# Tridiagonalisation of a 512 x 512 matrix: length, picked entry and reciprocal of a panel's first step issued ahead of the panel update, and its row sums waiting for single tiles

## The chip, the cores and the metric

The kernel runs on one core of a Trainium2 chip. The metric is device time in microseconds (us) for one execution of the whole program, median over runs. Before the change it is 4766.4 us (three runs, 4763.2 to 4768.65).

## The reference

Four graph layers, each followed by a residual and a layer norm. The change concerns the third alone, the eigendecomposition of a symmetric 512 x 512 matrix:

```python
deg = jnp.sum(A, axis=0) + jnp.sum(A, axis=1) - jnp.diagonal(A)
d_inv_sqrt = jnp.where(deg > 0, jax.lax.rsqrt(deg), 0.0)
L = jnp.diag(deg) - A
L_norm = d_inv_sqrt[:, None] * L * d_inv_sqrt[None, :]
_, U = jnp.linalg.eigh(L_norm)
agg = jnp.einsum('mn,bnd->bmd', U.T, features)
```

The kernel finds U by tridiagonalising L_norm with Householder reflections, bisecting the tridiagonal matrix for its eigenvalues and building vectors from them. All is fp32.

## The kernel before

**The matrix.** `X` holds the 512 x 512 matrix as four tiles (T = 4) of 128 rows by 512 columns. `steps()` yields 510 steps n = 1 to 510; step n removes one column. `ph = n // 128` is the first tile that is still alive, so 4, 3, 2 and then 1 tiles are live. `by_rows(ph)` is true while at least two are, that is up to n = 383.

**Panels.** Reflections are collected in `PW` (up to 32 pairs of vectors v and w) and applied to `X` in one go. `last` marks the final step of a panel (n = 31, 63, ..., 479, and 510); `k` is the position in the panel and k = 0 is its first step (n = 32, 64, ...; `new` in the code). Up to n + 1 = 352 the step after a panel end is a `by_rows` step: 11 panel ends, at n = 31 to 351, three that update four tiles (next step 32, 64, 96), four that update three (128, 160, 192, 224) and four that update two (256, 288, 320, 352).

**One step with by_rows.** The new column `a` lands in `PW[:, :, 0, 0]` (VectorE, line 534, semaphore `h_a`). From then on each engine walks its own list in program order; semaphores alone tie them:

- ScalarE squares the column and sums it per partition into `AC` (line 276, `h_sq`), later takes the root of the length (278), copies the picked entry (280), copies the row sums out of PSUM (282, `rowsum`), copies `v_col` (287) and builds the entry of v at the diagonal (289) once GpSimd has the norm (`h_nb`).
- TensorE multiplies the two vectors `lows` with `X` (line 331, "row sums", `h_rows`: for each row tile `kt` one matmul for each column tile `g`, into four 32-partition groups of one bank); then come three small products: `ones` with `AC` (the length, into `early`), `eye` with the column (the picked entry, into `apex`), and again `ones` with `AC` (into `pick[:, 256:]`, for the reciprocal). Line 203, `matmul_wide`, records all three, and the dot products below too. In a step with k > 0 the corrections by the panel's vectors follow. Then line 351 (entries of X at column n) and line 355 (row sums turned into a column, waits for `rowsum` from ScalarE), `keep_warm` (line 314: products whose result nobody reads, 256, 320, 512 and 512 columns for 4, 3, 2 and 1 live tiles), and the dot products (203), which wait for `QX` from VectorE and `v_col` from ScalarE.
- VectorE takes the reciprocal `RA` (478, waits `h_t`), at k = 0 copies `QX` (507), takes the inverses (465), works out `x_low` (519, 523) and, after the dot products, writes the next column (534).
- GpSimd turns root, picked entry and `RA` into the norm and its denominator (222 to 231).

**A panel end.** After the last column, TensorE transposes the panel in two halves (line 397; ScalarE copies the first out of PSUM, line 305, and VectorE the second, line 548), multiplies it out tile by tile (403, `h_up`), and VectorE subtracts each product from its tile of `X` (551, `h_X`). fp32 matmuls show as two records each. The step that follows begins with its row sums, behind one wait for all tiles:

```python
if new:
    e.wait_ge(h_X, updates(blk))
```

In the timeline a step with k = 0 therefore reads 397, 403, 551, 331, 203 (three products), 351, 355, 314, 203 (dot products), 534.

Of the kernel before, what the change touches and what calls it, by code (L numbers as in the profile page):

```python
# [22 lines left out]
P = 128  # L23
N = 512
T = N // P
# [40 lines left out]
def program(nc, ins, out):  # L66
    ctx = ExitStack()
    with ctx:
# [203 lines left out]
        def house_scalar(e):  # L272
            for j, n, ph, k, par, last, blk in steps():
                if by_rows(ph):
                    e.wait_ge(h_a, n)
                    e.activation(squares[:, ph:T], PW[:, ph:T, 0, 0], ACT.Square, accum_out=AC).then_inc(h_sq, 1)  # L276
                    e.wait_ge(h_dot, n)
                    e.activation(ROOT, early[:, 0:1], ACT.Sqrt, bias=tiny[:, :]).then_inc(h_root, 1)
                    e.wait_ge(h_al, n)
                    e.activation(ALS, apex[:, 0:1], ACT.Copy).then_inc(h_root, 1)  # L280
                    e.wait_ge(h_rows, n)
# [29 lines left out]
        def keep_warm(e, count):  # L311

            for width in count:
                e.matmul(bank[7][:, 0:width], ones[:, :], below[:, 0, 0:width], start=True, stop=True)  # L314

        def house_tensor(e):
            for j, n, ph, k, par, last, blk in steps():
# [3 lines left out]
                if by_rows(ph):  # L321
# [3 lines left out]
                    else:  # L325
                        e.wait_ge(h_a, 1)
                    if new:
                        e.wait_ge(h_X, updates(blk))
                    for kt in live:
                        for g in live:  # L330
                            mm = e.matmul(rows[32 * (g - ph):32 * (g - ph) + 2, 0:P], lows[:, kt, :],  # L331
                                          X[:, kt, g * P:(g + 1) * P], start=(kt == ph), stop=(kt == T - 1))
                    mm.then_inc(h_rows, 1)
                    e.wait_ge(h_a, n)
                    e.wait_ge(h_e, n)
                    e.wait_ge(h_sq, n)
                    matmul_wide(e, early, ones[:, :], AC, start=True, stop=True).then_inc(h_dot, 1)
                    matmul_wide(e, apex, eye[:, ph, n:n + 1].to_broadcast([P, P]), PW[:, ph, 0, 0:1],
                                start=True, stop=True).then_inc(h_al, 1)
                    if k:  # L340
# [3 lines left out]
                                    start=True, stop=True)  # L344
                    matmul_wide(e, pick[:, 256:], ones[:, :], AC, start=True, stop=True).then_inc(h_t, 1)
                    if k:
# [42 lines left out]
                if last:  # L389
# [4 lines left out]
                    for u in range(2):  # L394
                        for t in live:
                            for c in range(2):
                                mm = e.matmul(lbank[u][NBLK * (c ^ u):NBLK * (c ^ u) + NBLK, t * P:(t + 1) * P],
                                              PW[:, t, c, 1:1 + NBLK], ident[:, :], start=True, stop=True)
                        mm.then_inc(h_lt, 1)
                    e.wait_ge(h_lca, blk + 1)  # L400
                    e.wait_ge(h_lcv, blk + 1)
# [12 lines left out]
        def house_vector(e):  # L414
# [52 lines left out]
            for j, n, ph, k, par, last, blk in steps():  # L467
# [8 lines left out]
                if by_rows(ph):  # L476
                    e.wait_ge(h_t, turned(n) - (k > 0))
                    e.reciprocal(RA, pick[:, 256:257]).then_inc(h_off, 1)  # L478
                    if k:
# [65 lines left out]
                if last:  # L545
                    at = ph_next(n)
                    e.wait_ge(h_lt, 2 * blk + 2)
                    e.tensor_copy(lrow[:, 1, at * P:], lbank[1][0:2 * NBLK, at * P:]).then_inc(h_lcv, 1)
                    for t in range(at, T):
                        e.wait_ge(h_up, updates(blk) + t - at + 1)  # L550
                        e.tensor_tensor(X[:, t, at * P:], X[:, t, at * P:], ubank[t][:, at * P:], ALU.subtract).then_inc(h_X, 1)  # L551
# [1545 lines left out]
```

## Time and profile before

| | |
|---|---|
| median of the runs | 4766.4 us |
| the profiled execution, whole | 4773.34 us |
| its span on the core | 4771.4 us |
| its mean granted TensorE clock | 0.909 of full |
| TensorE matmul busy | 3835.7 us (80%) |
| VectorE busy | 3088.5 us (65%) |
| ScalarE busy | 1245.8 us (26%) |
| GpSimd busy | 1308.8 us (27%) |
| tridiagonalisation, first to last column | about 321 to 2601 us |

How to read it: the profile is one execution. Engines are called PE (TensorE matmul), PEld (its weight load), DVE (VectorE), ACT (ScalarE) and POOL (GpSimd). A timeline line gives start, duration, engine, source line and operation; the bracket at its end is how long the engine had been idle and what released it ("issue" is time for which the profile names no releaser). A row with xN is N instructions run together. Ends of matmuls are modelled, so a following one can start before the end shown. Granted clock 1.00 is full speed.

### The profile page before, as it was taken

To read this page: it belongs to the slowest core of one execution; us is meant where nothing else is said; L and a number is where in the kernel's file an instruction comes from. 1 tells how busy PE (TensorE), PEld (TensorE's weight loads), DVE (VectorE), ACT (ScalarE), POOL (GpSimd) and SP (SyncE) were. 2 spreads that over 40 slices of the span, in tenths; PEclk is the share of its full clock that TensorE was granted. 3 is DMA by queue.
4 is the path that set the end of the run, shared out by engine and by line. 5 is a ranking of instruction groups with operands and counts; after the bars stand their busy time and mean duration, and the time that the engine had idled before them with its cause. 6 is when DMAs were issued, how large, how long until landed. Compare 5 with 4: busy or idle time off the path is not lost. (4 is left out here: it accounts for less than half of the span.)

```text
span 4771.4 us, 88918 instructions
## 1 busy us (share of the span) xinstructions
PE 3835.7 (80%) x27514; PEld 2563.1 (54%) x27514; DVE 3088.5 (65%) x12822; ACT 1245.8 (26%) x4316; POOL 1308.8 (27%) x5439
## 2 busy tenths in 40 slices
PE   6549999999999999999999998999600036778887
PEld 2238888877777766666655444454300023545554
DVE  4555555555555555556777996999999962335555
ACT  1212222222222223323332221222100001136666
POOL 0015555555666666664333000000000000000000
PEclk8869999999999999999999999999855558988998
DMA  1000000000000000000000000000000000000000
GB/s 37 26 22 2 2 2 2 2 2 2 2 2 2 2 2 2 2 1 2 1 1 1 0 0 0 0 0 0 0 0 0 0 8 4 0 2 10 5 8 14
DMA packets 29914, 20.24 MB, mean 4 GB/s; under 512 B 2672, under 2 KB 28784, under 8 KB 29552
## 3 DMA queue, kind: packets, MB, share of 16 engines
q1 hardware_dynamic: 29552, 15.80, 1.1%
q8 instruction: 180, 2.95, 0.3%
q14 instruction: 182, 1.49, 0.1%
HBM read 11.61 MB, written 4.19 MB: 3 GB/s over the span
## 5 line engine op out<-in xcount | busy, mean ns | idle before, releaser
L314 PE MATMUL bank<-below,ones 128*128 128x320 f32 (+2 forms) x1274 | 516.6, 487 | 0.0
L203 PEld LDWEIGHTS bank<-QX,v_col 128*128 128x128 f32 x2550 | 322.4, 189 | 312.9 <-DVE QX L504 294.5
L908 PE MATMUL bank<-junk,fm 128*128 128x512 f32 x1024 | 460.3, 592 | 0.0
L203 PE MATMUL bank<-PW 128*128 128x128 f32 (+13 forms) x2978 | 437.2, 281 | 1.2 <-DVE PW L534 0.4
L203 PE MATMUL bank<-QX,v_col 128*128 128x128 f32 x2550 | 411.9, 291 | 21.1 <-ACT v_col L289 6.3
L203 PEld LDWEIGHTS bank<-PW 128*128 128x128 f32 x2978 | 381.6, 190 | 48.6 <-DVE PW L534 44.2
L203 PE MATMUL bank<-sc,ones 128*128 128x128 f32 x1532 | 333.4, 300 | 33.6 <-ACT arena L276 23.3
L2006 PE MATMUL bank<-stats,ones 128*128 128x1 f32 x2 | 0.6, 348 | 443.7 <-DVE stats L1314 443.7
L331 PE MATMUL bank<-X,arena 128*2 128x128 f32 x7392 | 320.3, 274 | 21.6 <-DVE X L551 8.0
L908 PEld LDWEIGHTS bank<-junk,fm 128*128 128x128 f32 x1024 | 194.6, 190 | 244.9 <-issue 244.9
L478 DVE RECIPROCAL sc<-bank 128x1 f32<-128x1 f32 x383 | 64.4, 168 | 395.0 <-PE bank L203 395.0
L203 PEld LDWEIGHTS bank<-sc,ones 128*128 128x128 f32 x1532 | 231.9, 191 | 130.2 <-issue 73.9
L203 PE MATMUL bank<-PW,eye 128*128 128x128 f32 (+7 forms) x1754 | 276.5, 273 | 0.0
L1507 POOL COPY xs<-XN 128x512 f32 x16 | 9.3, 612 | 973.1 <-DVEq L1550 787.9
L289 ACT ACTIVATE v_col<-eye,PW,NG 128x1 f32<-128x1 f32 x383 | 148.1, 387 | 425.2 <-POOL NG L229 425.2
L331 PEld LDWEIGHTS bank<-X,arena 128*2 128x2 f32 x7392 | 193.2, 84 | 95.8 <-DVE arena L523 31.6
L2006 PEld LDWEIGHTS bank<-stats,ones 128*128 128x128 f32 x2 | 0.5, 313 | 443.8 <-issue 443.8
L203 PEld LDWEIGHTS bank<-PW,eye 128*128 128x128 f32 x1754 | 237.6, 191 | 0.0
L276 ACT ACTIVATE arena<-PW 128x4 f32<-128x4 f32 (+2 forms) x383 | 79.0, 206 | 581.9 <-DVE PW L534 574.6
L250 POOL TENSOR_TENSOR sc<-PW 128x1 f32<-128x1 f32 x510 | 97.6, 191 | 476.7 <-DVE PW L540 476.7
L880 ACT ACTIVATE fm<-bank 128x512 f32<-128x512 f32 x128 | 76.5, 597 | 576.7 <-PE bank L908 576.7
L483 DVE TENSOR_TENSOR arena<-bank,PW 128x48 f32<-128x48 f32 (+45 forms) x742 | 182.9, 247 | 38.6 <-PE bank L203 32.5
(485 smaller groups left out, 8656.1 us busy)
## 6 DMA issues: line engine op xcount, KB each, us to landing
xs<-in_x SPq DMA_DIRECT2D x32, 256.0 KB, 2.9
out_dram<-arena SPq DMA_DIRECT2D x16, 256.0 KB, 2.3
adj<-in_adj SPq DMA_DIRECT2D x1, 1024.0 KB, 5.8
junk<-in_level_masks SPq DMA_DIRECT2D x1, 896.0 KB, 4.4
arena<-in_L_gnn_alpha_train SPq DMA_DIRECT2D x1, 256.0 KB, 2.9
arena<-in_L_gnn_b SPq DMA_DIRECT2D x4, 64.0 KB, 5.8
arena<-in_L_gnn_W SPq DMA_DIRECT2D x1, 192.0 KB, 2.2
w1raw<-in_L_gnn_W SPq DMA_DIRECT2D x1, 128.0 KB, 4.9
```

The lines of the kernel that those rows point to most:

```text
L203: return e.matmul(o, weights, m, **kw)
L250: e.tensor_tensor(MD, PW[:, ph, 0, 1 + k:2 + k], PW[:, ph, 1, 1 + k:2 + k], ALU.mult).then_inc(h_d, 1)
L276: e.activation(squares[:, ph:T], PW[:, ph:T, 0, 0], ACT.Square, accum_out=AC).then_inc(h_sq, 1)
L289: e.activation(v_col[:, ph:ph + 1], eye[:, ph, n:n + 1], ACT.Identity, scale=nEp[:, n:n + 1], bias=PW[:, ph, 0, 0:1]).then_inc(h_qs, 1)
L314: e.matmul(bank[7][:, 0:width], ones[:, :], below[:, 0, 0:width], start=True, stop=True)
L331: mm = e.matmul(rows[32 * (g - ph):32 * (g - ph) + 2, 0:P], lows[:, kt, :], X[:, kt, g * P:(g + 1) * P], start=(kt == ph), stop=(kt == T - 1))
L478: e.reciprocal(RA, pick[:, 256:257]).then_inc(h_off, 1)
L483: e.tensor_tensor(both[:, x].rearrange("p t c k -> p c t k"), (half(0, k), apart(k))[x][:, :, 1:1 + k].unsqueeze(2).to_broadcast([P, 2, li ...
L880: e.activation(hT[:, k, :], bank[4 + k][:, :], ACT.Copy).then_inc(d_h, 1)
L908: mm = e.matmul(bank[4 + k][:, :], hN[:, k, t, :], BT[:, t, :], start=False, stop=(t == T - 1))
L1507: e.tensor_copy(xs2[u], XN[:, b, :, :]).then_inc(e_x, 1)
L2006: e.matmul(bc[:, 0:1], ones[:, :], stats[:, 0:1], start=True, stop=True).then_inc(s_lm, 1)
```

## The change

The three small products of a panel's first step move out of their place behind the row sums. Two new helpers, `lengths` and `square_for_inverse`, issue them. Within a panel they stand where they stood. At a panel end whose next step is `by_rows`, TensorE issues them for step n + 1 between the transposes (397) and the panel product (403); the length and the picked entry then go to `bank[1]`, and ScalarE reads them there, waiting for the picked entry before it takes the root. VectorE takes the reciprocal of step n + 1 between its copy of the transposed panel (548) and the first subtraction (551). And the row sums of a panel's first step wait for `X` tile by tile, just ahead of the products of each row tile.

```diff
--- before.py
+++ after.py
@@ -274,10 +274,13 @@
                 if by_rows(ph):
                     e.wait_ge(h_a, n)
                     e.activation(squares[:, ph:T], PW[:, ph:T, 0, 0], ACT.Square, accum_out=AC).then_inc(h_sq, 1)
+                    new = k == 0 and n > 1
                     e.wait_ge(h_dot, n)
-                    e.activation(ROOT, early[:, 0:1], ACT.Sqrt, bias=tiny[:, :]).then_inc(h_root, 1)
+                    if new:
+                        e.wait_ge(h_al, n)
+                    e.activation(ROOT, (bank[1] if new else early)[:, 0:1], ACT.Sqrt, bias=tiny[:, :]).then_inc(h_root, 1)
                     e.wait_ge(h_al, n)
-                    e.activation(ALS, apex[:, 0:1], ACT.Copy).then_inc(h_root, 1)
+                    e.activation(ALS, bank[1][:, 256:257] if new else apex[:, 0:1], ACT.Copy).then_inc(h_root, 1)
                     e.wait_ge(h_rows, n)
                     e.activation(rowsum, rows[:, 0:P], ACT.Copy).then_inc(h_qs, 1)
                     if n > 1:
@@ -313,6 +316,19 @@
             for width in count:
                 e.matmul(bank[7][:, 0:width], ones[:, :], below[:, 0, 0:width], start=True, stop=True)
 
+        def lengths(e, n, at, first):
+
+            e.wait_ge(h_a, n)
+            e.wait_ge(h_e, n)
+            e.wait_ge(h_sq, n)
+            matmul_wide(e, at, ones[:, :], AC, start=True, stop=True).then_inc(h_dot, 1)
+            matmul_wide(e, first, eye[:, n // P, n:n + 1].to_broadcast([P, P]), PW[:, n // P, 0, 0:1],
+                        start=True, stop=True).then_inc(h_al, 1)
+
+        def square_for_inverse(e):
+
+            matmul_wide(e, pick[:, 256:], ones[:, :], AC, start=True, stop=True).then_inc(h_t, 1)
+
         def house_tensor(e):
             for j, n, ph, k, par, last, blk in steps():
                 live = range(ph, T)
@@ -324,25 +340,22 @@
                         e.wait_ge(h_am, 2 * j)
                     else:
                         e.wait_ge(h_a, 1)
-                    if new:
-                        e.wait_ge(h_X, updates(blk))
                     for kt in live:
+                        if new:
+                            e.wait_ge(h_X, updates(blk) + kt + 1 - T)
                         for g in live:
                             mm = e.matmul(rows[32 * (g - ph):32 * (g - ph) + 2, 0:P], lows[:, kt, :],
                                           X[:, kt, g * P:(g + 1) * P], start=(kt == ph), stop=(kt == T - 1))
                     mm.then_inc(h_rows, 1)
-                    e.wait_ge(h_a, n)
-                    e.wait_ge(h_e, n)
-                    e.wait_ge(h_sq, n)
-                    matmul_wide(e, early, ones[:, :], AC, start=True, stop=True).then_inc(h_dot, 1)
-                    matmul_wide(e, apex, eye[:, ph, n:n + 1].to_broadcast([P, P]), PW[:, ph, 0, 0:1],
-                                start=True, stop=True).then_inc(h_al, 1)
+                    if not new:
+                        lengths(e, n, early, apex)
                     if k:
                         e.wait_ge(h_w, j)
                         e.wait_ge(h_v, j)
                         matmul_wide(e, pick, eye[:, ph, n:n + 1].to_broadcast([P, P]), PW[:, ph, :, 0:1 + k],
                                     start=True, stop=True)
-                    matmul_wide(e, pick[:, 256:], ones[:, :], AC, start=True, stop=True).then_inc(h_t, 1)
+                    if not new:
+                        square_for_inverse(e)
                     if k:
                         for t in live:
                             mm = matmul_wide(e, bank[1], a_of(t), PW[:, t, :, 0:1 + k], start=(t == ph), stop=(t == T - 1))
@@ -397,6 +410,9 @@
                                 mm = e.matmul(lbank[u][NBLK * (c ^ u):NBLK * (c ^ u) + NBLK, t * P:(t + 1) * P],
                                               PW[:, t, c, 1:1 + NBLK], ident[:, :], start=True, stop=True)
                         mm.then_inc(h_lt, 1)
+                    if by_rows((n + 1) // P):
+                        lengths(e, n + 1, bank[1], bank[1][:, 256:])
+                        square_for_inverse(e)
                     e.wait_ge(h_lca, blk + 1)
                     e.wait_ge(h_lcv, blk + 1)
                     for t in live:
@@ -474,8 +490,9 @@
                 alpha = pick[:, 1:2]
 
                 if by_rows(ph):
-                    e.wait_ge(h_t, turned(n) - (k > 0))
-                    e.reciprocal(RA, pick[:, 256:257]).then_inc(h_off, 1)
+                    if k or n == 1:
+                        e.wait_ge(h_t, turned(n) - (k > 0))
+                        e.reciprocal(RA, pick[:, 256:257]).then_inc(h_off, 1)
                     if k:
                         for x in (1, 0):
                             if x == 0:
@@ -546,6 +563,9 @@
                     at = ph_next(n)
                     e.wait_ge(h_lt, 2 * blk + 2)
                     e.tensor_copy(lrow[:, 1, at * P:], lbank[1][0:2 * NBLK, at * P:]).then_inc(h_lcv, 1)
+                    if by_rows((n + 1) // P):
+                        e.wait_ge(h_t, turned(n + 1))
+                        e.reciprocal(RA, pick[:, 256:257]).then_inc(h_off, 1)
                     for t in range(at, T):
                         e.wait_ge(h_up, updates(blk) + t - at + 1)
                         e.tensor_tensor(X[:, t, at * P:], X[:, t, at * P:], ubank[t][:, at * P:], ALU.subtract).then_inc(h_X, 1)
```

## Rows read from the trace of the kernel before

**Rows 1.** Page of the run before, section 2: granted TensorE clock in 40 slices.

```profile
PEclk8869999999999999999999999999855558988998
```

**Rows 2.** Windows view (columns: us, busy us of each engine, granted clock), tridiagonalisation.

```profile
318.00:2604.00 2286.00, 2189.72 (x19602) 1662.24 (x19601) 1353.25 (x7392) 650.06 (x3075) 1263.51 (x5373) 1.00 0.01 2
```

**Rows 3.** Timeline (start us, us, engine, line), four-tile panel end, about 476 to 489.

```profile
477.98 0.19 ACT L276 ACTIVATION_READ_ACCUMULATOR arena<-PW 128x1 f32 x1
...
479.06 0.29 PEld L403 LDWEIGHTS bank<-arena 64*128 64x128 f32 x2 [1.12 <-issue]
...
480.22 0.69 DVE L551 TENSOR_TENSOR X<-X,bank 128x512 f32<-128x512 f32 x1 [1.28 <-PE bank L403]
...
482.80 0.69 DVE L551 TENSOR_TENSOR X<-X,bank 128x512 f32<-128x512 f32 x1 [0.17 <-PE bank L403]
...
483.63 1.05 PE L331 MATMUL bank<-X,arena 128*2 128x128 f32 x32 [0.87 <-DVE X L551]
484.62 0.30 PEld L203 LDWEIGHTS bank<-sc,ones 128*128 128x128 f32 x2 [0.22 <-issue]
...
484.83 0.30 PEld L203 LDWEIGHTS bank<-PW,eye 128*128 128x128 f32 x2
...
485.44 0.27 ACT L282 ACTIVATE arena<-bank 128x128 f32<-128x128 f32 x1
...
485.81 0.44 PE L355 MATMUL bank<-arena 128*128 128x128 f32 x2
...
486.09 0.59 PE L314 MATMUL bank<-below,ones 128*128 128x256 f32 x2
...
486.29 0.17 DVE L507 COPY QX<-bank 128x8 f32<-128x8 f32 x1 [0.53 <-PE bank L355]
...
487.51 1.13 PE L203 MATMUL bank<-QX,v_col 128*128 128x128 f32 x8 [0.83 <-ACT v_col L289]
...
488.78 0.23 DVE L534 SCALAR_TENSOR_TENSOR PW<-arena,bank 128x4 f32<-128x4 f32 x1 [0.45 <-PE bank L203]
```

**Rows 4.** Timeline, a three-tile panel end, about 1303 to 1313.

```profile
1304.43 0.19 ACT L276 ACTIVATION_READ_ACCUMULATOR arena<-PW 128x1 f32 x1
...
1305.27 1.58 PEld L403 LDWEIGHTS bank<-arena 64*128 64x128 f32 x6 [0.99 <-ACT arena L305]
...
1308.21 0.83 PE L331 MATMUL bank<-X,arena 128*2 128x128 f32 x18 [0.74 <-DVE X L551]
...
1309.79 0.27 ACT L282 ACTIVATE arena<-bank 128x128 f32<-128x128 f32 x1
...
1310.11 0.49 PE L355 MATMUL bank<-arena 128*128 128x126 f32 x2
...
1310.44 0.70 PE L314 MATMUL bank<-below,ones 128*128 128x320 f32 x2
...
1311.86 0.91 PE L203 MATMUL bank<-QX,v_col 128*128 128x128 f32 x6 [0.72 <-ACT v_col L289]
```

**Rows 5.** Timeline, a two-tile panel end, about 1608 to 1616.

```profile
1608.96 0.19 ACT L276 ACTIVATION_READ_ACCUMULATOR arena<-PW 128x1 f32 x1
...
1609.56 0.73 PEld L403 LDWEIGHTS bank<-arena 64*128 64x128 f32 x4 [0.86 <-ACT arena L305]
...
1611.30 0.60 PE L331 MATMUL bank<-X,arena 128*2 128x128 f32 x8 [0.60 <-DVE X L551]
...
1614.72 0.68 PE L203 MATMUL bank<-QX,v_col 128*128 128x128 f32 x4 [0.40 <-ACT v_col L289]
...
1615.54 0.23 DVE L534 SCALAR_TENSOR_TENSOR PW<-arena,bank 128x2 f32<-128x2 f32 x1
```

**Rows 6.** Windows view, from the last update to the next column.

```profile
656.43:663.00 6.57, 5.74 (x60) 4.62 (x64) 1.07 (x7) 1.08 (x5) 2.25 (x9) 0.74 0.00 0
...
1308.07:1312.90 4.83, 3.97 (x42) 2.95 (x45) 1.05 (x6) 1.04 (x5) 2.26 (x9) 1.00 0.00 2
2038.27:2043.43 5.16, 5.02 (x28) 3.71 (x30) 1.04 (x7) 1.08 (x5) 2.27 (x9) 0.67 0.00 0
```


## Prediction

> **What bounds the kernel now.** I read the page first, for the stage, then the windows view for its length, then the timeline of three panel ends, one of each width. The page's clock line shows full speed for most of the first six tenths [rows 1]; the stage of the change lies in there, from 318 to 2604 us: 2286 us, with PE busy 2189.72 and a granted clock that rounds to 1.00 [rows 2]. PE busy is no bound here, since it holds padding that nobody reads: the timeline shows every engine waiting in turn, a chain of short steps through semaphores. So I price the change on that chain, and only at the 11 panel ends that it touches (three of four tiles, four of three, four of two).
>
> A panel end has three parts. The *front* runs from the last column to the first subtraction; in it PE waits for copies and starts the panel product at 479.06. The *updates* are four subtractions from 480.22, the last ending at 482.80 + 0.69 = 483.49. They start 0.86 us apart ((482.80 - 480.22) / 3) and last 0.69, so the panel product, two records for each tile, sets their pace: 0.43 us for a record of 512 columns, 0.84 ns a column. The *tail* runs from 483.49 to the next column at 488.78: 5.29 us. In it the row sums start 0.14 us behind the last subtraction and take 1.05, three small products follow at 484.62, then the norm is worked out, and the dot products start at 487.51, released by `v_col` from ScalarE, hence by the norm. The row sums' own branch (copy 485.44, turning product 485.81, `QX` 486.29 to 486.46) had been ready for 1.05 us [rows 3]. The norm is thus the bound of the tail, and it depends on the last column alone, known before its squares are read out at 477.98: that is what the change takes out.
>
> **Tail, four tiles.** From the last subtraction (U): row sums start at U + 0.14 as before. Of their 32 records only the 8 of the last tile are left. 32 take 1.05 us and 8 of the narrow end take 0.60 [rows 3, 5], but there two column groups run together and here four; I take 0.025 us for a record ((1.05 - 0.27) / 31, with 0.27 for a record alone, an estimate from the 0.44 that the two of 485.81 take), so 24 fewer save 0.60 and the sums end at U + 0.59. The 24 others fit between the end of the panel product, about 482.8, and 483.49. Behind the sums ScalarE copies them at U + 0.63, the turning product follows 0.37 later (485.44 to 485.81) at U + 1.00, the padding 0.28 behind it (486.09) at U + 1.28. Two things now limit the dot products: `QX`, 0.48 + 0.17 behind the turning product and 0.05 for the wait, U + 1.70; and the padding, 2 x 256 columns at 0.84 ns = 0.43, U + 1.71. From dot products to column it is 1.27 (487.51 to 488.78) [rows 3]. Tail 2.98 instead of 5.29: 2.31 saved.
>
> **Tail, three tiles.** U = 1308.07, tail 4.83 [rows 6]. Sums at U + 0.14, 6 records of 18 left: 0.83 - 12 x 0.033 = 0.43 to 0.45, end U + 0.59; copy U + 0.63, turning product 0.32 later U + 0.95, padding 0.33 later U + 1.28, lasting 2 x 320 x 0.84 ns = 0.54: dot products at U + 1.82, and 1312.90 - 1311.86 = 1.04 to the column [rows 4, 6]: 2.86. Saved: 1.97. The padding is now what ends last, by 0.1 us over `QX`.
>
> **Tail, two tiles.** U = 1611.15 (the row sums start 0.15 later, at 1611.30), column at 1615.54: 4.39. 4 records of 8 left save 0.17, end U + 0.58; copy 0.62, turning product 0.94, padding 1.27, and 2 x 512 columns last 0.86: dot products at U + 2.13, 0.82 to the column [rows 5]: 2.95. Saved: 1.44. Here the padding hides 0.4 us that the change would give otherwise.
>
> Tails together: 3 x 2.31 + 4 x 1.97 + 4 x 1.44 = 20.6 us.
>
> **Front: what is added.** PE gets three products, six records, ahead of the panel product, and waits for ScalarE's squares, which stand behind ScalarE's copy of the panel. They are read out at 477.98 + 0.19 = 478.17, and PE starts about 0.11 behind ScalarE (485.44 + 0.27 to 485.81). Two pairs of weight loads start 0.21 to 0.22 apart (484.62, 484.83) [rows 3], so three keep PE for 0.66. The switch from the row sums (two columns of weights) to these products shows 0.22 us of idle with "issue" beside it [rows 3]; if switching to the panel product (64 rows of weights) costs the last load's 0.30 to its end and that 0.22, the block is 0.44 + 0.30 + 0.22 = 0.96. The bounds are 0.66 and 0.96; I take 0.96, since the idle shows at every such change of form. Four tiles: 478.28 + 0.96 = 479.24 against 479.06, 0.18 late (0 at the low end). Three: squares 1304.62, + 0.11 + 0.96 = 1305.69 against 1305.27 [rows 4], 0.42 (0.12). Two: 1609.15 + 0.11 + 0.96 = 1610.22 against 1609.56 [rows 5], 0.66 (0.36). Sum 3 x 0.18 + 4 x 0.42 + 4 x 0.66 = 4.9 us; low end 1.9.
>
> The Trainium skill bears on this choice, and against the change: TensorEngine Tiling (Array Packing), section Tiling Modes, says that a change of tiling mode (not just of tile) drains the engine. At a panel end the change adds one such switch in front of the panel product, where PE used to come idle anyway. Without the rule the fronts would cost 1.9 us, with it 4.9; the 0.22 us idle agrees with it.
>
> **Edits at nothing.** VectorE's reciprocal is as short as the `QX` copy, 0.17 us [rows 3], and its input is there about 0.9 us after the products' start: 479.2, 1610.2; VectorE would idle there for the panel product until 480.4 and 1610.96. If that cover went, 0.17 an end. The norm: products to dot products took 2.89 us (484.62 to 487.51), plus 0.22 for the root that now waits for the second product: ready at 481.4 (four) and 1612.4 (two) where the dot products want it at 485.4 and 1613.9. The three more waits on PE stand where it waits for VectorE anyway. GpSimd now works out the norm while VectorE subtracts, which the trace never shows together: for four tiles it is over before the last subtraction, for two it isn't. Bounds: 0 to one GpSimd instruction's length, about 0.3 us, at the four narrow ends (1.2); I take 0.
>
> **Clock.** Of the 11 tails, four ran partly at the lower of the two clock levels (1.2 instead of 2.4 GHz): granted 0.74 over the first of them, 0.67 over the last [rows 6]. They were longer than the same tail at full clock by 6.57 - 5.29 = 1.28 and 5.16 - 4.39 = 0.77, the two between by about the mean: 4.1 us. PE had just had idle time on both sides of the panel product; the change fills both. Bounds: all 4.1 us go, or none. I take half, 2.0.
>
> **Sum.** 20.6 - 4.9 + 2.0 = 17.7 us. The stage ends in a barrier of all engines and what follows waits for it, so all of it reaches the end. The profiled execution took 4773.34 us, would take 4755.6; it is 6.9 above the median of the runs, a difference that I take to be outside the change. From the median: 4766.4 - 17.7 = **4748.7 us**.
>
> **Rivals.**
> *The clock recovers fully and the switch costs nothing:* 20.6 - 1.9 + 4.1 = 22.8, 4743.6 us. For: the low clock comes only behind update stretches with idle beside them. Against: the 0.22 us idle. 0.12.
> *The waits for single tiles bring nothing* (row sums of one tile don't overlap the next subtraction, or the change doesn't do there what it says): 3 x 0.60 + 4 x 0.39 + 4 x 0.17 = 4.0 less, 13.7, 4752.7 us. Against: PE is free from the end of the panel product. 0.08.
> *The panel product waits for the products' full length:* three times the 0.44 that two such records last (485.81) [rows 3], plus 0.22, would be 1.54 for the block, 0.58 more an end, 6.4; gain 11.3, and 9.3 with no clock gain: 4757.1, at the edge of what can be told. The padding, too, could sit longer than the columns say. Against: starts 0.22 apart. 0.11.
> *Slower: the clock falls inside the panel ends.* If at each of the 11 the new mix of short waits and products took the clock down from the panel product on, its records would last twice as long, 8 x 0.43, 6 x 0.32 and 4 x 0.21 more: 3 x 3.4 + 4 x 1.9 + 4 x 0.85 = 21.2, and seven more tails would lose about 1.0 as the four do, 7.0. 28 against 15.7: 12 slower, 4779 us. It wins from about 1.4 us an end. For: 4 of 11 ends already fall. Against: none fell before the last subtraction, and PE's idle shrinks. 0.04.
>
> **How the numbers follow.** My forecast has 0.65. A measurement of this kernel can't tell less than about 0.2%, 9.5 us, from no change: below 4756.9 counts as faster. Forecast, first and second rival are faster (0.85), of the third a quarter (0.03), slower has 0.04 and the rest, 0.08, is no change. Range: best case 4743.6 less the run spread of 3 us, 4740; worst without the clock rival 20.6 - 4.9 - 1.2 - 4.0 = 10.5, 4755.9 plus 3, 4759.
>
> **What would show it.** In the timeline after: three products (203) between 397 and 403; first subtraction 0.2, 0.4 and 0.7 us later from the last column at four, three and two tiles; 8, 6 or 4 row-sum records behind the last subtraction; tails of 3.0, 2.9 and 2.95 us, with the padding (314) directly ahead of the dot products; granted clock 1.00 in more of the tails. Fronts later by over 1 us, row sums bunched behind the last subtraction, or dot products released by `v_col` would prove me wrong.

## The result: 28 us shorter, more than forecast

| | before | changed |
|---|---|---|
| median of the first comparison | 4766.97 us (4 runs) | 4738.89 us (4 runs, 4732.83 to 4743.13) |
| ratio | | 0.9941, 95% interval 0.9924 to 0.9958 |
| profiled execution, whole | 4773.34 us | 4743.13 us |
| its span | 4771.4 us | 4740.4 us |

28 us less (interval 20 to 36) where I had forecast 17.7; the median lies 1.1 us under the low end of my range. A second comparison gave 4740.54 (5 runs) against 4764.43 (21 runs): 24 us, ratio 0.9950, 0.9936 to 0.9963.

The page of the changed kernel shows the same clock line as [rows 1] but for two digits behind the tridiagonalisation; the windows view shows the stage, and the tails of one four-tile, one three-tile and one two-tile panel end (columns as in [rows 2]):

```profile
PEclk8869999999999999999999999999855558989988
```

```profile
316.00:2585.00 2269.00, 2190.17 (x19640) 1661.01 (x19640) 1353.68 (x7395) 650.85 (x3079) 1255.75 (x5374) 1.00 0.01 2
485.15:488.04 2.89, 2.88 (x34) 2.09 (x34) 0.81 (x5) 0.65 (x3) 0.84 (x4) 1.00 0.00 0
1296.03:1298.70 2.67, 2.61 (x24) 1.88 (x27) 0.79 (x6) 0.64 (x3) 0.86 (x4) 1.00 0.00 0
1595.60:1598.35 2.75, 2.75 (x20) 1.70 (x20) 0.81 (x6) 0.64 (x3) 1.26 (x6) 1.00 0.00 0
```

The stage is 2269 us where it was 2286 with margins of my choosing; from first to last column it is 2279.2 before and 2256.6 after (VectorE's line 534, now 551, first start to last start). 22.6 us of the 31 us between the two profiled spans lie there. The three tails are 2.89, 2.67 and 2.75 us, at full clock, where they were 5.29, 4.83 and 4.39.

The timeline of the changed kernel, the four-tile panel end of [rows 3] (line 347 is the row sums, 364 the entries of X, 368 the turning product, 317 the padding, 419 the panel product, 524 `QX`, 568 the reciprocal, 571 the subtractions, 551 the next column):

```profile
479.56 0.19 ACT L276 ACTIVATION_READ_ACCUMULATOR arena<-PW 128x1 f32 x1
...
479.86 0.30 PEld L203 LDWEIGHTS bank<-sc,ones 128*128 128x128 f32 x2 [0.34 <-issue]
...
480.30 0.30 PEld L203 LDWEIGHTS bank<-sc,ones 128*128 128x128 f32 x2
...
480.73 0.29 PEld L419 LDWEIGHTS bank<-arena 64*128 64x128 f32 x2
...
480.83 0.17 DVE L568 RECIPROCAL sc<-bank 128x1 f32<-128x1 f32 x1 [0.30 <-PE bank L203]
...
481.89 0.69 DVE L571 TENSOR_TENSOR X<-X,bank 128x512 f32<-128x512 f32 x1 [0.89 <-PE bank L419]
...
484.35 0.54 PEld L347 LDWEIGHTS bank<-X,arena 128*2 128x2 f32 x24 [0.76 <-issue]
...
484.46 0.69 DVE L571 TENSOR_TENSOR X<-X,bank 128x512 f32<-128x512 f32 x1 [0.17 <-PE bank L419]
485.20 0.11 PEld L347 LDWEIGHTS bank<-X,arena 128*2 128x2 f32 x8 [0.31 <-DVE X L571]
...
485.67 0.28 ACT L285 ACTIVATE arena<-bank 128x128 f32<-128x128 f32 x1 [4.68 <-PE bank L347]
...
486.04 0.45 PE L368 MATMUL bank<-arena 128*128 128x128 f32 x2
...
486.33 0.59 PE L317 MATMUL bank<-below,ones 128*128 128x256 f32 x2
486.53 0.17 DVE L524 COPY QX<-bank 128x8 f32<-128x8 f32 x1 [1.38 <-PE bank L368]
...
486.75 0.97 PEld L203 LDWEIGHTS bank<-QX,v_col 128*128 128x128 f32 x8 [0.23 <-DVE QX L524]
...
488.04 0.23 DVE L551 SCALAR_TENSOR_TENSOR PW<-arena,bank 128x4 f32<-128x4 f32 x1 [0.54 <-PE bank L203]
```

The three products start at 479.86, 0.11 us behind the squares' read-out (479.56 + 0.19), and the panel product follows at 480.73. The reciprocal fits ahead of the first subtraction. 24 row-sum weight loads run at 484.35 to 484.89, beside the last subtraction (484.46 to 485.15), and only 8 are left behind it, at 485.20. `QX` (486.53) now releases the dot products (486.75), no longer `v_col`. The two-tile panel end of [rows 5]:

```profile
1594.01 0.73 PEld L419 LDWEIGHTS bank<-arena 64*128 64x128 f32 x4
...
1595.65 0.09 PEld L347 LDWEIGHTS bank<-X,arena 128*2 128x2 f32 x4 [0.25 <-DVE X L571]
...
1596.74 1.02 PE L317 MATMUL bank<-below,ones 128*128 128x512 f32 x2
1596.94 0.16 DVE L524 COPY QX<-bank 128x4 f32<-128x4 f32 x1 [1.34 <-PE bank L368]
...
1597.17 0.19 PEld L203 LDWEIGHTS bank<-QX,v_col 128*128 128x128 f32 x1 [0.24 <-DVE QX L524]
...
1597.60 0.61 PE L203 MATMUL bank<-QX,v_col 128*128 128x128 f32 x4
...
1598.35 0.23 DVE L551 SCALAR_TENSOR_TENSOR PW<-arena,bank 128x2 f32<-128x2 f32 x1 [0.43 <-PE bank L203]
```

Here the wait is another. `QX` is there at 1597.10 and one weight load goes through at 1597.17, but the dot products start at 1597.60 only: the padding of 2 x 512 columns from 1596.74 on holds TensorE for 0.86 us.

### The profile page after: what moved, and what is told of

Same layout as the page of the kernel before. It is cut to its first block and busy times, and to the rows that moved or that the text cites. A ratio compares the mean times of both kernels' runs of the same rounds, so it can differ in the third digit from the quotient of the medians.

```text
span 4740.4 us, 88929 instructions
## 1 busy us (share of the span) xinstructions
PE 3822.4 (81%) x27514; PEld 2553.0 (54%) x27514; DVE 3089.1 (65%) x12822; ACT 1244.2 (26%) x4316; POOL 1301.0 (27%) x5439
## 5 line engine op out<-in xcount | busy, mean ns | idle before, releaser
L250 POOL TENSOR_TENSOR sc<-PW 128x1 f32<-128x1 f32 x510 | 96.6, 189 | 483.3 <-DVE PW L557 483.3
```

The lines of the kernel that those rows point to most:

```text
L250: e.tensor_tensor(MD, PW[:, ph, 0, 1 + k:2 + k], PW[:, ph, 1, 1 + k:2 + k], ALU.mult).then_inc(h_d, 1)
```

## Experiments

Fronts, updates and tails below are differences of starts and ends in the timelines, taken alike in every kernel; "ends" is their sum over the 11 panel ends (column before to column after). A "slow" end is one of the 11 in which the granted clock fell below full speed, and tails are given at full clock. These are a better measure than the whole: at full clock a front or a tail repeats within 0.01 us (with one exception, a three-tile tail of 3.76 where its like took 3.48, with the products behind), while the whole time of one kernel spreads over 10 to 24 us in one comparison.

| kernel | front 4 / 3 / 2 tiles | tail 4 / 3 / 2 tiles (full clock) | ends | first to last column | slow ends | behind the last column |
|---|---|---|---|---|---|---|
| before, first trace | 4.79 / 4.00 / 3.22 | 5.29 / 4.84 / 4.39 | 120.6 | 2279.2 | 4 | 2170.8 |
| before, second | same | same | 120.3 | 2279.4 | 3 | 2160.6 |
| before, third | same | same | 125.8 | 2284.5 | 6 | 2166.8 |
| changed, first | 4.87 / 4.33 / 3.79 | 2.89 / 2.67 / 2.75 | 98.0 | 2256.6 | 0 | 2160.8 |
| changed, second | same | same | 98.0 | 2255.9 | 0 | 2161.3 |
| changed, third | same | same | 98.0 | 2256.5 | 0 | 2161.0 |
| products ahead only | 4.87 / 4.33 / 3.78 | 3.64 / 3.19 / 3.06 | 104.8 | 2263.6 | 1 | 2174.0 |
| single-tile waits only | 4.79 / 4.01 / 3.22 | 4.54 / 4.31 / 4.07 | 111.0 | 2269.9 | 0 | 2154.1 |
| before, padded | 4.79 / 4.01 / 3.22 | 5.29 / 4.83 / 4.38 | 116.6 | 2273.8 | 0 | 2157.4 |
| fourth product | 5.10 / 4.55 / 4.01 | 2.89 / 2.67 / 2.75 | 100.5 | 2260.3 | 0 | 2160.6 |
| squares first | 4.79 / 4.08 / 3.43 | 2.89 / 2.67 / 2.75 | 95.3 | 2254.4 | 0 | 2172.8 |
| short padding | 4.87 / 4.33 / 3.79 | 2.89 / 2.65 / 2.41 | 96.6 | 2256.5 | 0 | 2164.3 |
| both | 4.79 / 4.08 / 3.43 | 2.89 / 2.65 / 2.41 | 93.9 | 2253.1 | 0 | 2157.2 |
| products behind | 4.79 / 4.01 / 3.22 | 3.57 / 3.49 / 3.39 | 105.1 | 2264.3 | 1 | 2163.2 |

Most expectations name a time from first to last column. Beside the 11 ends it holds steps that are alike in every kernel here and took 2157.3 to 2159.9 us, so it can't tell differences below 2 to 3 us. The kernel before took 4764.43 us beside the first four kernels below (the halves, the padded kernel, the changed kernel repeated), 4771.45 beside squares first, short padding, both and products behind, and 4773.89 beside the rest: whole times of different groups compare by their ratio to the kernel before alone.

### The two halves of the change

*Products ahead only:*

```diff
-                        if new:
-                            e.wait_ge(h_X, updates(blk) + kt + 1 - T)
+                        if new and kt == ph:
+                            e.wait_ge(h_X, updates(blk))
```

> The changed kernel, but the row sums of a panel's first step again wait for all tiles. Theory (the norm ahead of the update is the main part, the tile waits are worth the row-sum records that leave the tail): tails of 2.9, 2.7 and 2.75 us grow by about 0.6, 0.38 and 0.17 us, first to last column 2256.6 + 4.0 = 2260.6 us, whole time 4 us above the changed kernel. Rival (with the norm early, the row sums are the whole of the tail and each record counts more, since the padding and the turning product queue behind): over 7 us above it.

Measured: 4746.45 us, ratio 0.9961 (0.9947 to 0.9974). Tails 0.75, 0.52 and 0.31 us longer than the changed kernel's, where theory had 0.6, 0.38 and 0.17. The whole lies 5.9 us above the changed kernel, between theory (4) and rival (over 7); the ends lie 6.8 above, 5.6 for the waits and 1.3 for one slow tail at step 32.

*Single-tile waits only*, in the kernel before:

```diff
-                    if new:
-                        e.wait_ge(h_X, updates(blk))
                     for kt in live:
+                        if new:
+                            e.wait_ge(h_X, updates(blk) + kt + 1 - T)
                         for g in live:
```

> The kernel before, with row sums waiting for single tiles, and nothing else. Theory (the three products stand behind the row sums, so shorter row sums bring the norm forward by the same amount): tails 0.6, 0.38 and 0.17 us shorter, first to last column 2279.2 - 4.0 = 2275.2 us, with what the clock adds or takes. Rival (the norm's chain is the bound and is not moved): 2279 us, no change. A gain beyond 6 us would mean that the tile waits also keep the clock up.

Measured: 4752.87 us, ratio 0.9976 (0.9967 to 0.9985). Tails 0.75, 0.53 and 0.32 us shorter than the kernel before's: the same amounts from the other side, so the halves add. 3 x 0.75 + 4 x 0.53 + 4 x 0.31 = 5.6 us for the waits; my 4.0 was too low. The ends gained 9.6 us, beyond the 6 at which the expectation would see the clock at work: in this trace none of the 11 was slow, and the other 4.0 are that. The row sums of a four-tile end in the timeline of the first kernel (all behind the last subtraction) and of the second (its last wait, and what releases the dot products):

```profile
655.99 0.79 PEld L347 LDWEIGHTS bank<-X,arena 128*2 128x2 f32 x32 [1.67 <-issue]
...
657.14 0.28 ACT L285 ACTIVATE arena<-bank 128x128 f32<-128x128 f32 x1 [5.42 <-PE bank L347]
```

```profile
656.17 0.11 PEld L331 LDWEIGHTS bank<-X,arena 128*2 128x2 f32 x8 [0.31 <-DVE X L551]
...
658.17 0.17 DVE L507 COPY QX<-bank 128x8 f32<-128x8 f32 x1 [0.53 <-PE bank L355]
...
659.39 1.13 PE L203 MATMUL bank<-QX,v_col 128*128 128x128 f32 x8 [0.83 <-ACT v_col L289]
```

32 weight loads take 0.79 us, but the 8 of the last row tile take 0.11. The cost is one of row tiles, 0.25 us each, not of records: I had spread it evenly over the records and left the last eight a full quarter. In the second kernel `v_col` still releases the dot products, 1.05 us behind `QX` (658.34 to 659.39); that norm chain sits behind the row sums in TensorE's order, which is why shorter row sums pull it forward.

### The clock

One unread 256-column product on either side of the panel product, at the 11 panel ends of the kernel before:

```diff
+                    if by_rows((n + 1) // P):
+                        e.matmul(bank[1][:, 0:256], ones[:, :], below[:, 0, 0:256], start=True, stop=True)
                     e.wait_ge(h_lca, blk + 1)
                     e.wait_ge(h_lcv, blk + 1)
                     for t in live:
                         e.matmul(ubank[t][:, live[0] * P:], ...).then_inc(h_up, 1)
+                    if by_rows((n + 1) // P):
+                        e.matmul(bank[1][:, 0:256], ones[:, :], below[:, 0, 0:256], start=True, stop=True)
```

> The kernel before, with one unread 256-column product at each of the 11 panel ends between the transposes and the panel product, and one between the panel product and the row sums. Theory (the four slow tails of the kernel before come from TensorE's idle time on both sides of the panel product): granted clock 1.00 in all 11 tails, tails 5.29, 4.84 and 4.39 us, first to last column about 2275.2 us, 4.0 below before, fronts unchanged within 0.1 us. Rival (which tails are slow is the chance of an execution): again some slow tails, 2277 to 2281 us.

Measured: 4757.6 us, ratio 0.9989 (0.9980 to 0.9998); ends 116.6, 4.1 below the first trace. Windows view, a tail of each width:

```profile
484.53:489.81 5.28, 4.31 (x60) 3.43 (x64) 1.07 (x6) 1.04 (x5) 2.23 (x9) 1.00 0.01 3
1305.61:1310.44 4.83, 4.01 (x43) 2.95 (x45) 1.04 (x6) 1.04 (x5) 2.25 (x9) 1.00 0.01 2
2034.88:2039.27 4.39, 3.94 (x27) 2.40 (x28) 1.08 (x8) 1.04 (x5) 2.04 (x8) 1.00 0.00 0
```

All 11 tails ran at full clock, at no cost to the fronts. One trace can't exclude chance, so the kernel before and the changed kernel were each traced twice more, with no edit.

> The kernel before against itself. Theory (slow tails belong to the kernel before, since TensorE idles around its panel product, but which of the 11 they are is chance): 2 to 6 slow tails again, first to last column 2276.5 to 2281 us; without them it would be 2275.2. Rival (the four of the first trace were an accident): 0 slow tails, 2275.2 us. The time behind the last column is anything between 2154 and 2174 us.

> The kernel before a third time, for the same count: theory 2 to 6 slow tails, rival none.

> The changed kernel a third time. Theory: no slow tail among the 11, first to last column 2256.3 us within 0.7; rival (chance alone kept them away): one or more slow tails, 2257 to 2260 us.

Measured: the kernel before against itself, 4772.07 us, ratio 0.9997 (0.9986 to 1.0009), 3 slow ends; a single run of 4775.67 us, with 6; the changed kernel, a single run of 4739.7 us, with none. Windows view of three slow ends in the third trace of before (the first from within the update on), and, in the third trace of the changed kernel, of a four-tile tail and of a three-tile update with its tail:

```profile
655.00:665.06 10.06, 8.54 (x64) 5.09 (x67) 3.14 (x10) 1.08 (x5) 2.23 (x9) 0.66 0.00 0
1755.54:1761.79 6.25, 6.10 (x28) 4.26 (x30) 1.08 (x8) 1.08 (x5) 2.23 (x9) 0.53 0.00 1
1899.79:1905.61 5.82, 5.67 (x28) 3.92 (x30) 1.07 (x6) 1.19 (x5) 2.23 (x9) 0.57 0.00 1
```

```profile
482.45:485.34 2.89, 2.88 (x34) 2.10 (x34) 0.81 (x5) 0.65 (x3) 0.84 (x4) 1.00 0.00 0
1291.46:1295.98 4.52, 4.42 (x40) 2.55 (x41) 2.44 (x9) 0.64 (x3) 1.82 (x7) 1.00 0.00 0
```

Which ends fall differs from one execution to the next: ends 64, 128, 160 and 352 (number of the step behind) in the first trace, 192, 288 and 352 in the second, 64, 128, 224, 288, 320 and 352 in the third, so 352 alone in all three; and at four of these (352 in the second trace, 64, 288 and 320 in the third) the update itself was slower too. That they fall belongs to the kernel: 13 of 33 in three traces of before, none of 33 in three of the changed kernel. Against 116.6 the slow ends cost 4.1, 3.8 and 9.2 us. The changed kernel at panel ends fills idle time with the three products and the early row sums, as the padding did with its own. Which part it takes is not shown: in one trace each, the single-tile waits alone had no slow end, the products ahead alone had one, and the products behind had one (step 320, a tail of 5.93 us instead of 3.39).

The full clock holds for the 11 ends alone. The next panel end, step 384 with one live tile, is the same code in every kernel here, and its tail was slow in all three traces of the changed kernel (2.90, 2.76 and 2.76 us instead of 2.45) and in one of three of before. Windows view, first trace of the changed kernel and of before:

```profile
2157.87:2160.77 2.90, 2.90 (x10) 1.82 (x10) 1.63 (x13) 1.04 (x3) 0.51 (x3) 0.55 0.00 0
```

```profile
2179.90:2182.35 2.45, 1.96 (x10) 1.09 (x10) 1.63 (x12) 1.03 (x3) 0.50 (x3) 1.00 0.01 3
```

In all 14 traces it was slow in eight. Whether the change makes it likelier there is open; in the changed kernel it costs 0.3 to 0.5 us.

The rule of the Trainium skill, TensorE: Matmul & The Clock Gate, section Part 1: The HAM clock gate, that the window watched is free-running and doesn't start with the kernel, fits rows that differ between executions of one kernel.

### The changed kernel once more

> The changed kernel once more, against the kernel before. Theory (the change acts in the tridiagonalisation alone; of the 31 us between the two profiled executions 22.6 lie there, the rest is the TensorE clock of later stages and differs from one execution to the next): first to last column 2256.6 us within 0.5, the time behind the last column anywhere between 2158 and 2172 us, median of the runs 4739 to 4746. Rival (the later stages gain by the change, too): behind the last column 2161 us again, within 1, and 28 us between the medians.

Measured: 4740.54 us against 4764.43, ends 98.0 and 2255.9 us from first to last column (2256.5 in the third trace). Behind the last column it took 2161.3, which the rival asked for as well; but over the 14 traces of the table that stretch lies between 2154.1 and 2174.0 us without order of kernels: the shortest with the single-tile waits alone, 2172.8 and 2174.0 with two variants of the changed kernel, 2160.6 with the kernel before. What it does follow is the granted clock, as the theory said: the mean over the stretch was 0.838 or 0.839 in the three longest (2170.8 to 2174.0), 0.844 in the three of the changed kernel and 0.848 in the shortest, and over all 14 time and time spent at the lower level go together (correlation 0.97). The difference of 10 us between the first two traces there goes with the clock of later stages and is no effect that I can tie to the change; why that clock differs is open.

### What the front costs

A fourth product behind the three:

```diff
                         square_for_inverse(e)
+                        e.matmul(bank[2][:, 0:128], ones[:, :], below[:, 0, 0:128], start=True, stop=True)
```

> The changed kernel with a fourth, unread product of the same shape behind the three ahead of the panel product. Theory (the block costs three starts of 0.22 and 0.21 for the change of tiling mode, 0.87 us in all, and all of it is on the path): fronts longer by 0.22 at every end, 5.09, 4.55 and 4.01 us, first to last column 2256.3 + 2.4 = 2258.7 us. Rival (at four tiles the copies hide part of it, or the 0.21 is not a switch but a fixed wait): four-tile front 4.87 to 5.0.

Measured: 4752.85 us, ratio 0.9957 (0.9940 to 0.9974); fronts longer by 0.22 at every width, and ends by 2.5 us. From first to last column it was 4 us more: the steps that aren't touched were 1.1 us slower, and the slow tail at step 384 took 0.4 more than the changed kernel's. So the three products are wholly on the path. Squares ahead of ScalarE's copy:

```diff
                 if last:
+                    if by_rows((n + 1) // P):
+                        e.wait_ge(h_a, n + 1)
+                        nt = (n + 1) // P
+                        e.activation(squares[:, nt:T], PW[:, nt:T, 0, 0], ACT.Square, accum_out=AC).then_inc(h_sq, 1)
                     e.wait_ge(h_lt, 2 * blk + 1)
                     e.activation(lrow[:, 0, ph_next(n) * P:], ...)
```

(and not again in the step that follows).

> The changed kernel, with the squares of a panel's first step ahead of ScalarE's copy of the transposed panel, so that TensorE needn't wait for them between transposes and panel product. Theory (the fronts grew by 0.08, 0.33 and 0.57 us because the three products start behind the squares and hold the panel product for 0.87 us): products 0.12, 0.22 and 0.33 us earlier, fronts 4.79, 4.11 and 3.46 us, first to last column 2256.3 - 2.5 = 2253.8 us. Rival (what holds the panel product is the change of tiling mode and the copies, not the start of the products): fronts unchanged, 2256.3 us.

Measured: 4741.03 us, ratio 0.9931 (0.9918 to 0.9944); ends 2.7 us shorter. Timeline of a two-tile end (line 415 the transposes, 424 the panel product, 203 the first of the three products):

```profile
1589.45 0.19 ACT L311 ACTIVATION_READ_ACCUMULATOR arena<-PW 128x1 f32 x1
...
1589.91 0.80 PEld L415 LDWEIGHTS bank<-ident,PW 128*32 128x32 f32 x16 [1.16 <-DVE PW L562]
...
1590.91 0.30 PEld L203 LDWEIGHTS bank<-sc,ones 128*128 128x128 f32 x2 [0.20 <-issue]
...
1591.03 0.42 DVE L570 COPY arena<-bank 64x256 f32<-64x256 f32 x1 [1.04 <-PE bank L415]
...
1591.77 0.73 PEld L424 LDWEIGHTS bank<-arena 64*128 64x128 f32 x4
```

The products start at 1590.91, 0.20 behind the last load of the transposes, and the panel product 0.86 us later: the block keeps its length and moves forward as a whole. The second copy of the panel had ended at 1591.45 and three starts of 0.22 at 1591.57, so the last 0.2 us to 1591.77 is no wait for the copies.

### What the tail costs

```diff
-                keep_warm(e, FILL_T[ph])
+                keep_warm(e, (256,) if new and by_rows(ph) else FILL_T[ph])
```

> The changed kernel, with 256 columns of unread products in a panel's first step where it has 320 (three tiles) and 512 (two). Theory (padding now ends last at two tiles, by 0.43 us over QX, and at three by 0.1): tails 2.90, 2.57 and 2.32 us, first to last column 2256.3 - 2.1 = 2254.2 us, clock still 1.00 in the 11 tails. Rival (the vector at the diagonal or the low parts end last right behind it): tails unchanged. Rival of the clock: slow tails come back, about 0.8 us each.

Measured: 4741.6 us, ratio 0.9937 (0.9924 to 0.9950); tails 2.65 and 2.41, no slow one. At two tiles the dot products start 1.57 us behind the last subtraction (1595.72) where it was 2.00, 0.43 earlier as forecast, but the tail is only 0.34 shorter (2.41, forecast 2.32). At three tiles it is 0.02 shorter where 0.1 was forecast: the first weight loads of the dot products had already gone through beside the padding, at 1297.61, and start at 1297.60 with less of it. The ends gained 1.4 us of the 2.1; from first to last column (2256.5) nothing of it can be seen, since the steps not touched took 1.6 us more. At two tiles:

```profile
1597.29 0.69 PE L203 MATMUL bank<-QX,v_col 128*128 128x128 f32 x4
...
1597.43 0.23 DVE L536 SCALAR_TENSOR_TENSOR arena<-QX,sc,below 128x2 f32<-128x2 f32 x1
1597.70 0.21 DVE L540 SCALAR_TENSOR_TENSOR arena<-eye,arena 128x1 f32<-128x1 f32 x1
...
1597.83 0.21 DVE L476 SCALAR_TENSOR_TENSOR QX<-QX,NG 128x2 f32<-128x2 f32 x1
...
1598.13 0.23 DVE L551 SCALAR_TENSOR_TENSOR PW<-arena,bank 128x2 f32<-128x2 f32 x1
```

Behind the dot products of 1597.29 the next column follows VectorE's own list (`x_low` 1597.43, 1597.70, `QX` 1597.83), and its line has no bracket of idle time: VectorE is late next.

> Squares first and short padding together in the changed kernel. Theory (front and tail are parts of one chain and add): 2256.3 - 2.5 - 2.1 = 2251.7 us from first to last column, whole time 4.6 us below the changed kernel. Rival (one hides the other): less than 3 us.

Measured: 4744.42 us, ratio 0.9941 (0.9929 to 0.9953); ends 93.9, 4.1 below the changed kernel, the sum of the two (2.7 and 1.4) and less than the theory's 4.6, by what the short padding fell short. This version beats both kernels in the timeline; in the whole time its 4 us can't be told from the changed kernel.

### Products behind the panel product

```diff
-                    if by_rows((n + 1) // P):
-                        lengths(e, n + 1, bank[1], bank[1][:, 256:])
-                        square_for_inverse(e)
                     e.wait_ge(h_lca, blk + 1)
                     e.wait_ge(h_lcv, blk + 1)
                     for t in live:
                         e.matmul(ubank[t][:, live[0] * P:], ...).then_inc(h_up, 1)
+                    if by_rows((n + 1) // P):
+                        lengths(e, n + 1, bank[1], bank[1][:, 256:])
+                        square_for_inverse(e)
```

(and the reciprocal behind the subtractions).

> The changed kernel, with the three products behind the panel product instead of ahead of it, and the reciprocal behind the subtractions. Theory (ahead, they cost the fronts 3.8 us; behind, they cost nothing at the front, but the reciprocal comes late and the norm, about 1.7 us behind the last subtraction, ends together with QX and padding): fronts 4.79, 4.00 and 3.22, tails 0 to 0.4 us longer than 2.90, 2.67 and 2.75; first to last column 2252.5 to 2256 us. Rival (with four tiles the products and the row sums of three tiles don't fit behind the panel product): four-tile tails over 3.3 us.

Measured: 4751.75 us, ratio 0.9962 (0.9948 to 0.9976). First to last column 2264.3 us, where the theory had at most 2256. Fronts as forecast, but tails 0.7, 0.8 and 0.6 us longer than the changed kernel's, where the theory had at most 0.4. At four tiles the rival was right (3.57, over its 3.3), and for its reason: the row sums of the first three tiles do not fit any more. Timeline, four tiles (last subtraction ends at 483.21):

```profile
482.85 0.30 PEld L203 LDWEIGHTS bank<-sc,ones 128*128 128x128 f32 x2
...
483.28 0.76 PEld L347 LDWEIGHTS bank<-X,arena 128*2 128x2 f32 x32
...
485.49 0.97 PEld L203 LDWEIGHTS bank<-QX,v_col 128*128 128x128 f32 x8 [0.24 <-DVE QX L524]
```

All 32 weight loads of the row sums stand behind the last subtraction, and `QX` releases the dot products, with `v_col` ready just before it (485.38 and 485.43): the tail is about that of the products ahead alone, 3.64. From the third product to the row sums it is again 0.43, though the first tile of `X` had been ready since 480.64. Timeline, two tiles (last subtraction ends at 1597.65):

```profile
1598.10 0.17 DVE L571 RECIPROCAL sc<-bank 128x1 f32<-128x1 f32 x1 [0.44 <-PE bank L203]
...
1599.70 0.39 ACT L292 ACTIVATE v_col<-eye,PW,NG 128x1 f32<-128x1 f32 x1 [0.69 <-POOL NG L229]
...
1600.23 0.68 PE L203 MATMUL bank<-QX,v_col 128*128 128x128 f32 x4
```

Here the norm ends last again: reciprocal 1598.10, norm, `v_col` 1599.70, dot products 1600.23. The products finish behind the subtractions, since two-tile updates are short. Being early by a panel product is what the change lives on: behind it, the products hold up the row sums at four tiles and leave the norm last at two (at three, norm and padding end together).

## Why the prediction was wrong

The mechanism stood, each step where it was put, and the sum that was built on it failed: 17.7 us for the stage, 22.6 measured. Three of its terms were mis-sized, all the same way: the clock (2.0 us, measured 4.1), the tails (20.6, measured 22.4) and the fronts (4.9, measured 3.8). That alone would have stayed inside the range, whose low end allowed 22.8 us and 3 us of spread. The median fell out of it by what the stage does not hold, 5.5 us of the 28.1, for which the 3 us of spread were too little; repeated, the comparison gave 23.9 us less, inside the range. That the one comparison came out beyond it was in part a draw.

- **Tail.** I had the norm chain leaving the path, the row sums' branch next, `QX` and padding about even at four tiles, padding alone at two: the timelines show each. At three the padding does end last, by 0.1, but that was worth only 0.02 (short padding). Sizes: 2.31, 1.97 and 1.44 forecast, 2.40, 2.17 and 1.64 measured, in all 22.4 for 20.6. The missing 1.8 us is nearly all the row sums, 5.6 us for 4.0: the step "I take 0.025 us for a record" (and its likes at three and two tiles), where a row tile less gave 0.25 to 0.31. The norm's own part I had at 16.6 and it was 16.8.
- **Front.** "I take 0.96": 0.87 was measured (479.86 to 480.73), three starts of 0.22 and 0.21 more where the form of the weights changes. 0.09 too much at each end, 3.8 us in all instead of 4.9. The fourth product confirms 0.22 a product; that the 0.21 is the drain that TensorEngine Tiling (Array Packing) in the Trainium skill tells of fits, and it is no wait for the copies (squares first, and the same 0.43 ahead of the row sums with the products behind); but no kernel took the switch away, so it stays open.
- **Clock.** "I take half, 2.0": the largest miss of the sum. All of it went, 4.1 us in the trace that I had, 3.8 and 9.2 in two more. I had taken the clock's loss from one execution as if it were the kernel's; it is a draw, and the bound "all 4.1 us go" was no upper bound.
- **Sum.** In the stage 22.6 us in the first pair of traces: 22.4 + 4.1 - 3.8, to rounding. What is left to the 28.1 of the medians, 5.5 us, the stage does not show. With the mean clock loss of three traces of before, 5.7 instead of 4.1, the sum would be 24.3 (an estimate), next to the 23.9 of the comparison repeated; the stretch behind the last column differs by up to 20 us between executions, with its clock. My allowance of 3 us for the spread of runs was too small for both.
- **Rivals.** The single-tile waits did bring something, the panel product did not wait for the full length, and the clock did not fall at the changed kernel's 11 ends (it did at step 384, for 0.3 to 0.5 us). The first rival's 22.8 us are the nearest to the 22.6 of the stage, but in part by luck: it was right on the clock, while its free switch (fronts 1.9 us, measured 3.8) made up for tails that were too small. That the clock can fall within an update is real, but in the kernel before (update at step 64 of its third trace: 4.27 instead of 3.26 us).

## What to carry to other kernels

A chain that depends only on data known before a bulk update belongs ahead of it, if each engine's list lets it start early and its head is short: here 0.87 us ahead of the update bought 1.3 to 1.65 us behind it. When that chain has left the path, look for what was put in as filler: padding sized for the old chain can end last in the new one. A lower clock in one trace of a kernel is one draw; count it in several before pricing it, and measure an edit worth a few us on the stage's own timeline, since the whole can't show it.

## What was not expected of the hardware

- Row-sum products in four column groups cost by row tile (0.25 us at four groups, 0.26 at three, 0.31 at two), while the weight loads of the last tile alone are through in 0.11 us.
- TensorE's clock fell in 13 of 33 panel ends of the kernel before, in a different set each time, to 0.53 of full over the worst tail, and never in 77 panel ends of the changed kernel and its variants with the norm and the row sums both early (the changed kernel three times, squares first, short padding, both, fourth product). At the one-tile end behind them, step 384, it fell in five of those seven.
- The stretch behind the last column, with the same instructions in every kernel here, took between 2154 and 2174 us, longer as its mean granted clock went from 0.848 to 0.838.
